# Value products of a graph layer: weight kinds by PSUM bank, or graphs by PSUM bank

### What is the reference?

```python
u = einsum('bid,bjd->bij', h, h) / temper
delta = softmax(u, axis=-1) * adjacency_matrix
attn = delta / (sum(delta, axis=-1, keepdims=True) + 1e-10)
hl, hs, hr = h @ wl.T + b_l, h @ ws.T + b_s, h @ wr.T + b_r
diag_a = diagonal(attn, axis1=1, axis2=2)
ctx = (einsum('bij,bjd->bid', attn * upper, hl) + diag_a[..., None] * hs
       + einsum('bij,bjd->bid', attn * lower, hr))
o = (ctx - mean) / sqrt(var + LN_EPS) * g + beta      # mean and var of ctx over its 384 values
return relu(o)
```

### Which lines change?

A bank now holds one graph instead of one kind of value. For each graph and each of the nine part products there are two products with 64 weight columns (the nodes of that graph): one with the UP weights into partitions 0 to 63, one with the LOW weights into partitions 64 to 127. SELF stays as it was. The attention of a tile is masked once, upper in the one half of the partitions and lower in the other. The mix is then, for each graph and each of the three part products, one product with 64 weight columns (the nodes of that graph) that contracts over all 128 partitions, so over both kinds of values at once. The biases of UP and LOW are put down by a 64-row product each that chooses the bias by the half of the output partitions; SELF takes a 32-row product. GpSimd prepares two selection matrices in place of the matrix of ones, and one mask from two halves, at the start, and the biases arrive in five transfers instead of three.

```diff
@@ sync: biases
-            for kind in range(3):
-                sp.dma_start(bias_f[STRIP * kind:STRIP * (kind + 1), :, :].rearrange("p l n -> p (l n)"),
-                             b_gcn[kind].partition_broadcast(STRIP)).then_inc(bias_in, 16)
+            for row, kind in ((0, UP), (STRIP, LOW), (2 * STRIP, UP), (3 * STRIP, LOW), (2, SELF)):
+                sp.dma_start(bias_f[row:row + 2, :, :].rearrange("p l n -> p (l n)"),
+                             b_gcn[kind].partition_broadcast(2)).then_inc(bias_in, 16)
@@ gpsimd: constants
-            pool.memset(ones[:, :], 1.0).then_inc(const_done, 1)
+            pool.memset(pick_ul[:, :], 0.0).then_inc(const_done, 1)
+            pool.memset(pick_s[:, :], 1.0).then_inc(const_done, 1)
...
+            for quarter in range(4):
+                pool.wait_ge(const_done, 11 + quarter)
+                half = NODES * (quarter % 2)
+                pool.memset(pick_ul[STRIP * quarter:STRIP * quarter + 2, half:half + NODES],
+                            1.0).then_inc(const_done, 1)
+            pool.wait_ge(const_done, 15)
+            pool.memset(pick_s[0:2, :], 0.0).then_inc(const_done, 1)
+            pool.wait_ge(const_done, 16)
...
+            pool.wait_ge(const_done, 17)
+            pool.tensor_copy(mask[NODES:P, :], mask_low[NODES:P, :]).then_inc(const_done, 1)
...
-            pool.wait_ge(const_done, 12)
+            pool.wait_ge(const_done, 18)
@@ tensor: biases
                 for kind in kinds:
-                    strip = slice(STRIP * kind, STRIP * (kind + 1))
-                    pe.matmul(bank[kind][:, 0:D], ones[strip, :], bias_h[strip, layer, :], start=True,
-                              stop=False)
+                    if kind == SELF:
+                        pe.matmul(bank[kind][:, 0:D], pick_s[:, :], bias_h[0:STRIP, layer, :], start=True,
+                                  stop=False)
+                    else:
+                        rows = slice(NODES * kind, NODES * (kind + 1))
+                        pe.matmul(bank[kind][:, 0:D], pick_ul[rows, :], bias_h[rows, layer, :], start=True,
+                                  stop=False)
@@ tensor: values
-                    pe.wait_ge(gcn_lo[layer], kind + 1)
+                    pe.wait_ge(gcn_lo[layer], 3 if kind == SELF else 2)
                 for n in products:
                     c, (a, b) = n // 3, parts[n % 3]
-                    last = pe.matmul(bank[kind][:, 0:D], hT[layer][:, a, c, :], wg[:, layer, b, kind, c, :],
-                                     start=False, stop=(n == 3 * KC - 1))
+                    if kind == SELF:
+                        last = pe.matmul(bank[SELF][:, 0:D], hT[layer][:, a, c, :], wg[:, layer, b, SELF, c, :],
+                                         start=False, stop=(n == 3 * KC - 1))
+                    else:
+                        graph = slice(NODES * kind, NODES * (kind + 1))
+                        for side in (UP, LOW):
+                            last = pe.matmul(bank[kind][NODES * side:NODES * (side + 1), 0:D],
+                                             hT[layer][:, a, c, graph], wg[:, layer, b, side, c, :],
+                                             start=False, stop=(n == 3 * KC - 1))
@@ tensor: mix
-                for kind in (UP, LOW):
-                    for a, b in parts:
-                        last = pe.matmul(dst, attT[layer][:, kind, a, :], hv[layer][:, kind, b, :],
-                                         start=(kind == UP and (a, b) == (HI, HI)),
-                                         stop=(kind == LOW and a == LO))
+                for a, b in parts:
+                    for graph in range(2):
+                        rows = slice(NODES * graph, NODES * (graph + 1))
+                        last = pe.matmul(dst[rows, :], attT[layer][:, a, rows], hv[layer][:, graph, b, :],
+                                         start=((a, b) == (HI, HI)), stop=(a == LO))
@@ vector: mask_att
-                dve.tensor_tensor(attT[layer][:, :, :, :],
-                                  attT_ps.unsqueeze(1).broadcast_to([P, 2, 2, P]),
-                                  mask[:, :, :].unsqueeze(2).broadcast_to([P, 2, 2, P]),
-                                  ALU.mult).then_inc(att_done[layer], 1)
+                dve.tensor_tensor(attT[layer][:, :, :], attT_ps,
+                                  mask[:, :].unsqueeze(1).broadcast_to([P, 2, P]), ALU.mult).then_inc(att_done[layer], 1)
```

More of the change, by code:

```diff
@@ L106, in build @@
         gout = sb("gout", [P, HID], f32)
-        ones = sb("ones", [P, P], f16)
+        pick_ul = sb("pick_ul", [P, P], f16)
+        pick_s = sb("pick_s", [STRIP, P], f16)
         ident = sb("ident", [P, P], f16)
         eye = sb("eye", [P, NODES], f32)
-        mask = sb("mask", [P, 2, P], f16)
+        mask = sb("mask", [P, P], f16)
+        mask_low = sb("mask_low", [P, P], f16)
         m_half = sb("m_half", [P, 1], f32)
@@ L132, in build @@
         att = [sb(f"att{i}", [P, 2, 2, NODES], f16) for i in range(LAYERS)]
-        attT = [sb(f"attT{i}", [P, 2, 2, P], f16) for i in range(LAYERS)]
+        attT = [sb(f"attT{i}", [P, 2, P], f16) for i in range(LAYERS)]
         hv = [sb(f"hv{i}", [P, 2, 2, D], f16) for i in range(LAYERS)]
@@ L328, in _ @@
             pool.memset(m_half[:, :], -0.5).then_inc(const_done, 1)
-            pool.memset(ones[:, :], 1.0).then_inc(const_done, 1)
+            pool.memset(pick_ul[:, :], 0.0).then_inc(const_done, 1)
+            pool.memset(pick_s[:, :], 1.0).then_inc(const_done, 1)
             pool.memset(ident[:, :], 0.0).then_inc(const_done, 1)
             pool.memset(eye[:, :], 0.0).then_inc(const_done, 1)
-            pool.memset(mask[:, :, :], 1.0).then_inc(const_done, 1)
-            pool.wait_ge(const_done, 5)
+            pool.memset(mask[:, :], 1.0).then_inc(const_done, 1)
+            pool.memset(mask_low[:, :], 1.0).then_inc(const_done, 1)
+            pool.wait_ge(const_done, 7)
             pool.affine_select(out=ident[:, :], in_=ident[:, :], compare_op=ALU.not_equal, fill=1.0, base=0,
@@ L337, in _ @@
                                pattern=[[-1, NODES]], channel_multiplier=1).then_inc(const_done, 1)
-            pool.affine_select(out=mask[:, :, 0:NODES], in_=mask[:, :, 0:NODES], compare_op=ALU.is_gt,
-                               fill=0.0, base=NODES, pattern=[[0, 2], [0, NODES]],
+            pool.affine_select(out=mask[:, :], in_=mask[:, :], compare_op=ALU.is_gt, fill=0.0, base=0,
+                               pattern=[[0, 2], [-1, NODES]], channel_multiplier=1).then_inc(const_done, 1)
+            pool.affine_select(out=mask_low[:, :], in_=mask_low[:, :], compare_op=ALU.is_gt, fill=0.0,
+                               base=NODES, pattern=[[0, 2], [1, NODES]],
                                channel_multiplier=-1).then_inc(const_done, 1)
[L342 to L345, removed]
+            for quarter in range(4):
[6 more added lines that the diff above has]
+            pool.wait_ge(const_done, 16)
             pool.affine_select(out=eye[:, :], in_=eye[:, :], compare_op=ALU.not_equal, fill=1.0,
@@ L688, in _ @@
         def _(pe):
-            pe.wait_ge(const_done, 12)
+            pe.wait_ge(const_done, 18)
             parts = ((HI, HI), (HI, LO), (LO, HI))
@@ L868, in gcn_largest @@
                 if SELF in kinds:
-                    dve.wait_ge(bias_in, 48)
+                    dve.wait_ge(bias_in, 80)
                     dve.tensor_reduce(absw[:, 4 * layer + 3:4 * layer + 4], bias_f[:, layer, :], X, ALU.max,
@@ L1214, in prepare @@
                     ffn_scale_of(0)
-            dve.wait_ge(const_done, 12)
+            dve.wait_ge(const_done, 18)
             for row in range(2):
                 dve.tensor_reduce(pick[:, row:row + 1],
-                                  ident[:, :].rearrange("p (s r) -> p s r", r=STRIP)[:, :, row], X,
-                                  ALU.max).then_inc(pick_done, 1)
+                                  ident[:, :].rearrange("p (s r) -> p s r", r=STRIP)[:, :, row:4:2],
+                                  mybir.AxisListType.XY, ALU.max).then_inc(pick_done, 1)
             dve.wait_ge(pick_done, 2)
```

### What did one profiled run look like?

How to read it: one execution, slowest core, us unless ns; L and a number is a source line. 1 busy time by engine, 2 the same in 40 slices (tenths; PEclk the granted TensorE clock), 3 DMA queues, 4 the chain that set the end, 5 groups by cost and what they waited for, 6 DMA issues and landing times.

```text
span 1374.2 us, 32826 instructions
## 1 busy us (share of the span) xinstructions
PE 1190.4 (87%) x9920; PEld 685.6 (50%) x9920; DVE 1210.6 (88%) x3756; ACT 811.5 (59%) x1567; POOL 958.8 (70%) x1749
## 2 busy tenths in 40 slices
PE   3555899999999999999999999999999999999984
PEld 1223555555555555555555555555555555555542
DVE  6455999999999999999999999999999999999974
ACT  2454666656656665666566556655666566656653
POOL 2244777777777777777777777777777777777763
PEclk9778999999999999999999999999999999999996
DMA  8000000000000000000000000000000000000000
GB/s 320 1 8 7 26 14 26 27 26 12 25 25 25 12 25 25 21 17 25 25 17 21 25 25 12 25 25 25 12 25 25 25 12 25 25 25 13 20 12 18
DMA packets 29562, 37.84 MB, mean 28 GB/s; under 512 B 11504, under 2 KB 28016, under 8 KB 29264
## 3 DMA queue, kind: packets, MB, share of 16 engines
q1 hardware_dynamic: 29520, 37.34, 8.4%
HBM read 24.74 MB, written 12.58 MB: 27 GB/s over the span
## 4 chain that ended last, share of the span: by engine, by line
POOL 50%; issue 26%; DVE 17%; PE 3%; ACT 3%; DVEq 1%; POOLq 1%; ACTq 0%
POOL co L410 8%; POOL cg L407 7%; POOL yg L431 5%; POOL sm L383 4%; POOL x L420 4%; POOL sm L369 4%; POOL sc L369 4%; POOL hrow L415 3%; DVE cx L1011 3%; POOL hrow L379 2%; POOL sy L369 2%; POOL s L369 2%; POOL keep L383 2%; POOL sm L401 1%; DVE sy L1094 1%
## 5 line engine op out<-in xcount | busy, mean ns | idle before, releaser
L748 PE MATMUL bank<-wg,hT 128*128 128x384 f16 x3456 | 621.6, 329 | 0.0
L748 PEld LDWEIGHTS bank<-wg,hT 128*128 128x128 f16 x3456 | 319.2, 98 | 220.3 <-issue 40.2
L431 POOL TENSOR_TENSOR yg<-y,gout 128x512 f32<-128x512 f32 x128 | 165.6, 1294 | 8.0 <-DVE y L1083 8.0
L768 PE MATMUL bank<-hv,attT 128*128 128x384 f16 x768 | 147.7, 329 | 1.9 <-DVE attT L1003 1.9
L410 POOL TENSOR_TENSOR co<-cg,lnb 128x384 f32<-128x384 f32 x128 | 139.2, 1087 | 10.0
L554 ACT ACTIVATE ex<-small,sm 128x64 f32<-128x64 f32 x128 | 39.9, 312 | 179.5 <-DVE sm L954 178.1
L547 ACT ACTIVATE hT<-turn 128x768 f16<-128x768 f16 x128 | 103.4, 808 | 70.3 <-PE turn L702 70.3
L756 PE MATMUL small<-ident,att 128*128 128x128 f16 x256 | 36.2, 223 | 124.2 <-DVE att L991 124.2
L996 DVE TENSOR_TENSOR hv<-bank,hv 128x384 f16<-128x384 f32 x256 | 140.8, 550 | 2.7 <-ACT hv L561 0.4
L369 POOL TENSOR_TENSOR sc<-sc,m_half 128x1 f32<-128x1 f32 x64 | 55.3, 865 | 123.9 <-DVE sc L1041 123.9
L407 POOL TENSOR_TENSOR cg<-cn,lnw 128x384 f32<-128x384 f32 x128 | 127.7, 998 | 6.0 <-DVE cn L1027 4.0
(11 more groups left out here) (120 smaller groups left out, 2681.1 us busy)
## 6 DMA issues: line engine op xcount, KB each, us to landing
xr<-x SPq DMA_DIRECT2D x64, 192.0 KB, 2.3
out<-res SPq DMA_DIRECT2D x64, 192.0 KB, 1.9
stage_gcn<-w_gcn SPq DMA_DIRECT2D x6, 576.0 KB, 6.7
stage_in<-w_in SPq DMA_DIRECT2D x1, 3072.0 KB, 16.1
adjr<-adj SPq DMA_DIRECT2D x64, 32.0 KB, 2.0
stage_gcn<-w_out SPq DMA_DIRECT2D x1, 1536.0 KB, 6.5
gout<-g_out SPq DMA_DIRECT2D x1, 512.0 KB, 9.9
lnw<-ln_w SPq DMA_DIRECT2D x1, 384.0 KB, 9.2
```

The lines of the kernel that those rows point to most:

```text
L431: pool.tensor_tensor(yg[:, cols], y[:, cols], gout[:, cols], ALU.mult).then_inc(yg_done, 1)
L748: last = pe.matmul(bank[kind][:, 0:D], hT[layer][:, a, c, :], wg[:, layer, b, kind, c, :], start=False, stop=(n == 3 * KC - 1))
L768: last = pe.matmul(dst, attT[layer][:, kind, a, :], hv[layer][:, kind, b, :], start=(kind == UP and (a, b) == (HI, HI)), stop=(kind == LOW ...
```

### How fast was the old version?

| what | value |
|---|---|
| time, median of 3 (lowest to highest) | 1377.0 us (1376.3 to 1378.76) |
| span of the profiled execution | 1374.2 us |
| PE busy | 1190.4 us, 87% |
| PEld busy | 685.6 us, 50% |
| DVE busy | 1210.6 us, 88% |
| ACT busy | 811.5 us, 59% |
| POOL busy | 958.8 us, 70% |

### What was expected?

DVE's own work was taken to set the step, with some 1.5 us of slack per step on TensorE. The sum was 1377 - 17 (masks) - 4 (shorter waits) + 2 (start), about 1358 us, range 1335 to 1382.

### Did it help?

The kernel needs nearly the same time, 0.42% less.

The changed kernel takes 1372.24 us (median of 5, 1371.8 to 1372.81) where the kernel before takes 1378.68 us on the same chips. The ratio is 0.9958 (95% interval 0.9945 to 0.997), so the change is 6.4 us faster by the medians (5.8 us by the ratio), a third of the 19 us that were forecast. The kernel before scattered between 1375.59 and 1379.14 us over 25 executions in three sets, with medians of 1376.46, 1377.51 and 1378.68 us, so the size of the gain is known to within some 2 us. The profiled execution took 1372.68 us, with a span of 1370.9 us.

The account below looks back on a forecast made before the run.

Parts of the forecast that it names:

- DVE's own work sets the step: DVE, steady step: nearly full and the one waited for; mask 416 to about 283 ns twice per step, 0.27 us, 17 us over 64 tiles.
- Shorter waits of DVE after the mix and tanh: DVE's waits behind the mix and tanh: claimed to shrink, 4 us off the total.
- TensorE about breaks even, and its slack covers it: TensorE: mix 1.07 to about 0.54 us twice per step, against longer biases and pair losses; some 1.5 us slack per step.
- a forecast of 0.2 us more per layer: TensorE's biases: no longer all side by side, SELF comes after, about 0.2 us more per layer.
- The feared case: TensorE: pairs don't overlap at 384 columns, 36 more 160 ns products add 5.8 us per step, some 1650 us; chance of slower 0.20.
- the sign taken for it: TensorE's 18 score products: 22 ns each against 27 ns one after the other, taken to show that 64-column products overlap.
- The start, 2 us: Kernel start: GpSimd's longer constants may cost 2 us.

### Why was the prediction wrong?

The forecast was 1358 us: two mask operations per step, each 133 ns shorter, both paid, 17 us; some 4 us more from shorter waits; 2 us lost at the start. Measured was 1372.24 us, 6.4 us faster than before. Of the nearly 13 us that are missing, some 8 are the mask of layer 0 and 4 the waits. The length of the shorter mask was forecast right: 283 ns, as measured.

**The main cause of the measured outcome.** Of the two mask operations only that of layer 1 is paid. It shortens the step from 19.74 to 19.61 us, some 8 us in all. With the mask of layer 1 alone put back to its old size the changed kernel took 1379.63 us; with that of layer 0 alone put back it took 1371.24 us. From the roughly 8 us the start takes 2.5 us, which leaves between 5 and 6, near the measured 6.4. In the two traced executions slower products at the end took another 1.8 us.

**The step that failed: "DVE's own work sets the step", so 0.27 us per step.** DVE was nearly full, but not free of waits: once per step it stood 0.42 us for a tanh of ACT. The operation of DVE that needs that tanh, the gate, starts 3.30 us after the layer-0 attention in both kernels, because TensorE stood idle until that attention, turned it and the layer-1 rows and then did the projection for tanh, and ACT evicted the turned rows before it came to tanh. The mask of layer 0 lies between the attention and that wait. It became 0.13 us shorter and the wait 0.13 us longer (0.55 us). With the second half of the projection ahead of the turn on TensorE, and its tanh ahead of the eviction on ACT, the wait was gone, the kernel took 1342.49 us, and the same 133 ns of the layer-0 mask cost 0.12 us per step when they were put back there (5.9 us in the time). So it was the wait, and nothing else about that operation. The row that showed it was in view: 8.8 us of waiting over 21 steps. It was read as small. For a saving ahead of it its size doesn't matter: as long as DVE waits there at all, and the end of the wait is fixed by something earlier, each saving in between only makes the wait longer, here from 0.42 to 0.55 us.

**"Shorter waits of DVE after the mix and tanh", 4 us.** Wrong in sign: the wait for tanh grew. The halved mix didn't shorten it, since the mix comes after the projection in TensorE's order. Ahead of the sum that reads the mix DVE stood idle for 1.7 us in 400 us, before and after, so there was next to nothing to win.

**"TensorE about breaks even, and its slack covers it".** Right. The half-width pairs overlap (36 in 3.12 us, 18 full ones in 3.10), the mix fell from 1.07 to 0.51 us, the biases of layer 1 rose from 0.27 to 0.53 us (a forecast of 0.2 us more per layer), and TensorE's idle time before the layer-0 attention is 1.3 us where it was 1.5. With the shorter masks alone in the kernel before, TensorE's part left out, the step was 19.60 us as well. The feared case, pairs one after the other and 1650 us, did not come. That the pairs overlap fully was partly luck: the sign taken for it was 22 ns for a score product where 27 would be one after the other, and full overlap, by the same rate, would have been about 14.

**The start, 2 us.** About right, in part by luck: 2.5 us. DVE begins 1.06 us later behind the longer constants, which was the reason given, but the reduction over partitions on GpSimd begins 2.5 us later. Why the second is more than the first stays open; no run separated the longer constants from the five bias transfers. With the masks alone, and the old start, the kernel took 1368.73 us, 8.8 us below the kernel before, where the whole change gave 6.4.

### What carries over to other kernels?

A saving on the busiest engine is worth nothing if that engine waits further on, and the end of that wait hangs on something before the saving. So for each operation that a change shortens, go on along its engine to the next wait, and follow that wait back over the other engines: if the chain begins ahead of the operation, the saving turns into waiting, however short the wait is; if it begins behind the operation, the wait moves along and the saving is kept. Measure the distance between the chain's two ends before and after; if it is the same to 0.01 us, the chain is the limit, and cutting it by order alone (here 0.48 us per step) can be worth more than the change.

### What did the runs show of the hardware?

Two products of 64 columns that use the same 128 rows and stream 384 columns each run fully side by side, into two halves of the partitions of one bank, at 87 ns per product against 172 ns for a full one (3.12 us over 36, 3.10 us over 18). What the switch between forms costs can be seen too. In the changed kernel, PE's timeline:

```profile
710.48 1.65 PE L766 MATMUL bank<-wg,hT 128*64 128x384 f16 x18
712.07 0.62 PE L820 MATMUL turn<-ident,yr 128*128 128x128 f16 x8
```

and in the kernel before, the same place:

```profile
711.64 1.64 PE L748 MATMUL bank<-wg,hT 128*128 128x384 f16 x9
713.12 0.61 PE L801 MATMUL turn<-ident,yr 128*128 128x128 f16 x8
```

From the start of the values to the start of the turns it is 1.59 us with the half-width form and 1.48 us without, 0.11 us for leaving it. The group of 36 half-width products is also 0.10 us longer to the next group than 18 full ones (3.04 us, 702.39 to 705.43, against 2.94, 703.54 to 706.48), so the price goes with the change of form and not with the number of products. The Trainium skill, "TensorEngine Tiling (Array Packing)", section Key Properties, states that a change of tiling mode drains the engine; the trace fits that, at about 0.1 us, though it doesn't show a drain as such.

The attention of layer 0 takes DVE three times as long as the same operation of layer 1. In the changed kernel it starts at 717.58 us and takes 1.09 us; layer 1:

```profile
726.35 0.35 DVE L1010 SCALAR_TENSOR_TENSOR att<-em,sm,att 128x128 f16<-128x128 f32 x1
```

The layer-0 one runs beside an operation of POOL that begins 0.05 us earlier:

```profile
717.53 0.99 POOL L428 TENSOR_TENSOR x<-co,xr 128x384 f32<-128x384 f32 x1
```

DVE's operation ends at 718.67, 0.15 us after POOL's. The Trainium skill, "SBUF — State Buffer", section Summary: rules for kernel authors, states that a DVE operation with two SBUF inputs and a GpSimd operation that reads SBUF block each other: the second to issue waits until the first has finished. The trace fits that (DVE's operation reads em and att), and no run here moved the one away from the other. The two operations of DVE ahead of it are long in layer 0 as well (0.83 and 0.95 us, against 0.29 and 0.28 in layer 1). An estimate from these rows: the three together lose some 2 us of each 19.6 us step, far more than the mask could give; that GpSimd is the cause for all three is not shown.
